# Weights split pair by pair, the second batch's x in halves, and the last group's closing norm in halves

## The diff under test

Weights: six pieces of one pair each (256 columns) instead of one of six pairs (1536 columns). On ScalarE the piece of pair 2 stays in step 0 where the large one stood, and the pieces of pairs 3 to 7 go to the ends of steps 0 to 4; on VectorE pair 2 stays at the end of step 0, and pairs 3 to 7 go behind the first two row minima of steps 1 to 5. The second batch's x: two pieces of 512 columns instead of one of 1024; ScalarE does them at the ends of steps 3 and 4, VectorE in steps 4 and 5. TensorE waits for its pair's weights in each step up to 6. Closing norm: the last expert's combination, the statistics, the root, the scaling and the store of the last group run for two halves of two blocks.

```diff
-        X_PARTS = [slice(0, HALF), slice(HALF, T), slice(T, B * T)]
-        W_PARTS = [slice(0, 2 * P), slice(2 * P, 4 * P), slice(4 * P, PAIRS * 2 * P)]
+        X_PARTS = [slice(n * HALF, (n + 1) * HALF) for n in range(B * T // HALF)]
+        W_PARTS = [slice(n * 2 * P, (n + 1) * 2 * P) for n in range(PAIRS)]
...
-                    if s in (0, 1):
+                    if 0 <= s < PAIRS - 1:
                         pe.wait_ge(w_low_ready, s + 3)
                     if s == PAIRS - 1:
                         pe.wait_ge(x_low_ready, len(X_PARTS))
...
@@ scalar, in step s
                 exponentials(s, 7)
-                if s == 2:
-                    split_x(2)
                 if has(s, "k"):
                     high(s + 1, "q")
                     high(s + 1, "k")
...
                 for i in BLOCKS_AT[1:]:
                     exponentials(s, i)
+                if s + 3 < PAIRS:
+                    split_w(s + 3)
+                if s in (3, 4):
+                    split_x(s - 1)
...
@@ vector, in step s
                 minimum(s, (7,), 7)
+                if 3 <= s + 2 < PAIRS:
+                    split_w(s + 2)
+                if s in (4, 5):
+                    split_x(s - 2)
                 minimum(s, (6,), 6)
                 invert_sums(s, 7)
-                if s == 2:
-                    split_x(2)
                 if has(s, "k"):
                     low(s + 1, "q")
                     low(s + 1, "k")
...
@@ sync
+        for h in range(2):
+            sp.wait_ge(final_ready, GROUPS + h)
+            sp.dma_start(out[:, half_rows(h), :], final[:, half_rows(h), :]).then_inc(stored[LAST + h], 16)
...
@@ gpsimd
-        norm_root(nc, pool, norm4, 3, minus_half)
+        for h in range(2):
+            j = half_blocks(h)
+            pool.wait_ge(norm4["variance_ready"], LAST * GB + (h + 1) * GB // 2)
+            nc.gpsimd.tensor_scalar(shifted[:, j], moments[:, j, 1], EPS, None, ALU.add).then_inc(norm4["shifted_ready"], 1)
+            pool.wait_ge(norm4["shifted_ready"], LAST + 1 + h)
+            nc.gpsimd.tensor_tensor(inverse[:, j], shifted[:, j], minus_half[:, j], ALU.pow).then_inc(norm4["inverse_ready"], 1)
...
@@ vector, combination of the last expert
             for j in range(GB):
                 n = g * GB + j
+                if step == GROUPS * E1 - 1 and j == GB // 2:
+                    m.then_inc(expert_read, 1)
+                    statistics4_half(0)
                 m = nc.vector.scalar_tensor_tensor(y[:, n, :], output_bank[step % 2][:, j * P:(j + 1) * P],
...
+        def statistics4_half(h):
+            stats, moments = norm4["stats"][LAST % 2], norm4["moments"][LAST % 2]
+            dve.wait_ge(expert_read, GROUPS * E1 + h)
+            dve.wait_ge(final_ready, LAST - 1)
+            for j in range(GB)[half_blocks(h)]:
+                nc.vector.bn_stats(stats[:, j, :], y[:, LAST * GB + j, :]).then_inc(norm4["stats_ready"], 1)
+            dve.wait_ge(norm4["stats_ready"], LAST * GB + (h + 1) * GB // 2)
+            for j in range(GB)[half_blocks(h)]:
+                nc.vector.bn_aggr(moments[:, j, :], stats[:, j, :]).then_inc(norm4["variance_ready"], 1)
...
-        statistics4(GROUPS - 1)
-        apply4(GROUPS - 1)
+        statistics4_half(1)
+        apply4_half(0)
+        apply4_half(1)
```

More of the change, by code:

```diff
@@ L115, in softmax_attention @@
         masks = sb("masks", [P, T], BF16)
-        X_PARTS = [slice(0, HALF), slice(HALF, T), slice(T, B * T)]
-        W_PARTS = [slice(0, 2 * P), slice(2 * P, 4 * P), slice(4 * P, PAIRS * 2 * P)]
-        x_loaded = [sem(f"x_loaded{n}") for n in range(len(X_PARTS))]
+        X_PARTS = [slice(n * HALF, (n + 1) * HALF) for n in range(B * T // HALF)]
+        W_PARTS = [slice(n * 2 * P, (n + 1) * 2 * P) for n in range(PAIRS)]
+        x_loaded = [sem(f"x_loaded{n}") for n in range(3)]
         w_loaded = sem("w_loaded")
@@ L169, in _ @@
             sp.dma_start(w_parts[:, 1:, :], pairs[:, 1:, :]).then_inc(w_rest_loaded, 16)
-            sp.dma_start(x_raw[:, X_PARTS[2]], x_t[P:2 * P, :]).then_inc(x_loaded[2], 16)
+            sp.dma_start(x_raw[:, T:], x_t[P:2 * P, :]).then_inc(x_loaded[2], 16)
             sp.dma_start(wo[:, :, :], w_o).then_inc(w_o_loaded, 16)
@@ L310, in split_x @@
             def split_x(n):
-                act.wait_ge(x_loaded[n], 16)
+                act.wait_ge(x_loaded[min(n, 2)], 16)
                 nc.scalar.activation(x_hi[:, X_PARTS[n]], x_raw[:, X_PARTS[n]], ACT.Copy).then_inc(x_high_ready, 1)
@@ L1399, in rows, with half_rows, half_blocks @@
         return slice(g * GB, (g + 1) * GB)
+    LAST = GROUPS - 1
+    def half_rows(h):
+        return slice(LAST * GB + h * GB // 2, LAST * GB + (h + 1) * GB // 2)
+    def half_blocks(h):
+        return slice(h * GB // 2, (h + 1) * GB // 2)
     def two(name, shape, dt=F32):
@@ L1465, in mixture_of_experts @@
     final_ready = sem("final_ready")
-    stored = [sem(f"stored{g}") for g in range(GROUPS)]
+    stored = [sem(f"stored{n}") for n in range(GROUPS + 1)]
     norm4 = norm_buffers(sb, sem, "norm4")
     def sync_program(sp):
-        for g in range(GROUPS):
+        for g in range(LAST):
             sp.wait_ge(final_ready, g + 1)
             sp.dma_start(out[:, rows(g), :], final[:, rows(g), :]).then_inc(stored[g], 16)
-        for g in range(GROUPS):
-            sp.wait_ge(stored[g], 16)
+        for h in range(2):
+            sp.wait_ge(final_ready, GROUPS + h)
+            sp.dma_start(out[:, half_rows(h), :], final[:, half_rows(h), :]).then_inc(stored[LAST + h], 16)
+        for n in range(GROUPS + 1):
+            sp.wait_ge(stored[n], 16)
     def gpsimd_program(pool):
@@ L1491, in gpsimd_norms @@
         norm_root(nc, pool, norm4, 2, minus_half)
-        norm_root(nc, pool, norm4, 3, minus_half)
+        shifted, moments, inverse = (norm4[name][LAST % 2] for name in ("shifted", "moments", "inverse"))
+        for h in range(2):
[4 more added lines that the diff above has]
+            nc.gpsimd.tensor_tensor(inverse[:, j], shifted[:, j], minus_half[:, j], ALU.pow).then_inc(norm4["inverse_ready"], 1)
     def turn_x3(pe, g):
@@ L1775, in statistics4, with apply4_half @@
             norm_statistics(nc, dve, norm4, g, y[:, rows(g), :])
+        def statistics4_half(h):
[7 more added lines that the diff above has]
+                nc.vector.bn_aggr(moments[:, j, :], stats[:, j, :]).then_inc(norm4["variance_ready"], 1)
+        def apply4_half(h):
+            moments, inverse = norm4["moments"][LAST % 2], norm4["inverse"][LAST % 2]
+            dve.wait_ge(norm4["inverse_ready"], LAST + 1 + h)
+            for j in range(GB)[half_blocks(h)]:
+                n = LAST * GB + j
+                m = nc.vector.tensor_scalar(final[:, n, :], y[:, n, :], moments[:, j, 0:1], inverse[:, j:j + 1],
+                                            ALU.subtract, ALU.mult)
+            m.then_inc(final_ready, 1)
         def apply4(g):
```

## The program it belongs to

```python
def _L0_attn_ref(x, W_K, W_Q, W_V, W_O):          # x: 2 x 1024 x 128
    k = jnp.einsum('ahe,bce->bach', W_K, x)
    q = jnp.einsum('ahe,bce->bach', W_Q, x)
    v = jnp.einsum('ahe,bce->bach', W_V, x)
    scores = jnp.einsum('bach,baCh->bacC', k, q)
    masked = jnp.tril(scores) - 10000000000.0 * (1.0 - mask)
    attn = jax.nn.softmax(masked / np.sqrt(d_head), axis=-1)
    z = jnp.einsum('bach,bacC->baCh', v, attn)
    ...
x = _layernorm(x + _L0_attn_ref(...))
x = _layernorm(x + _L0_ffn_ref(...))
x = _layernorm(x + _L1_attn_ref(...))
x = _layernorm(x + _L1_ffn_ref(...))              # mixture of 8 experts; its norm is the closing one
```

## Baseline

| | us |
|---|---|
| time, median of 3 runs (607.86 to 608.19) | 608.06 |
| time of the profiled execution | 608.07 |
| its span in the trace | 606.2 |
| TensorE matmul busy (93% of the span) | 565.1 |
| ScalarE busy (73%) | 443.2 |
| VectorE busy (71%) | 430.1 |
| GpSimd busy (26%) | 157.3 |
| mean granted TensorE clock, share of full | 0.988 |

### One profiled run, no edit

How to read it: one execution, slowest core, us unless ns; L and a number is a source line. 1 busy time by engine, 2 the same in 40 slices (tenths; PEclk the granted TensorE clock), 3 DMA queues, 4 the chain that set the end, 5 groups by cost and what they waited for, 6 DMA issues and landing times. The chain is left out here.

```text
span 606.2 us, 12090 instructions
## 1 busy us (share of the span) xinstructions
PE 565.1 (93%) x4395; PEld 337.1 (56%) x4395; DVE 430.1 (71%) x1219; ACT 443.2 (73%) x794; POOL 157.3 (26%) x344
## 2 busy tenths in 40 slices
PE   6899999999999999999997999799999899999992
PEld 5565566566656655665554498633433333377882
DVE  4677766776676677667676437857787777778886
ACT  5777877878787878787878515489999999943440
POOL 0021111111111111112111132164765544432024
PEclk9999999999999999999999999989999999999997
DMA  6000000000000000000000040200000000000001
GB/s 212 1 1 2 0 1 2 2 1 2 0 2 2 1 2 1 1 2 2 1 2 1 1 136 2 71 2 1 2 2 2 1 1 2 2 2 2 1 2 69
DMA packets 4730, 8.14 MB, mean 13 GB/s; under 512 B 928, under 2 KB 3008, under 8 KB 4672
## 3 DMA queue, kind: packets, MB, share of 16 engines
q1 hardware_dynamic: 4672, 7.38, 3.7%
HBM read 6.33 MB, written 1.05 MB: 12 GB/s over the span
## 5 line engine op out<-in xcount | busy, mean ns | idle before, releaser
L302 ACT ACTIVATE a_e<-a_e,a_min 128x1024 f32<-128x1024 f32 (+7 forms) x256 | 195.3, 765 | 36.2 <-DVE a_min L365 35.4
L365 DVE CUSTOM_DVE_ANT_0 a_e<-psum,a_masks 128x1024 f32<-128x1024 f32 (+7 forms) x256 | 179.9, 754 | 42.0 <-PE psum L214 42.0
L229 PE MATMUL psum<-a_e,a_vs 128*64 128x512 f32 (+3 forms) x768 | 143.6, 501 | 6.3 <-POOL a_vs L436 5.5
L1033 ACT ACTIVATE z_t<-psum 128x1024 f32<-128x1024 f32 x144 | 134.5, 1047 | 6.9 <-PE psum L861 6.6
L436 POOL TENSOR_TENSOR a_vs<-a_v,a_rec 128x128 f32<-128x128 f32 x128 | 52.5, 411 | 295.0 <-DVE a_rec L373 205.3
L229 PEld LDWEIGHTS psum<-a_e,a_vs 128*64 128x64 f32 x768 | 47.5, 136 | 82.6 <-issue 43.7
L956 PE MATMUL psum<-z_t,m_v 128*32 128x512 f32 (+3 forms) x832 | 77.2, 471 | 3.1 <-DVE z_t L1204 1.6
L214 PE MATMUL psum<-a_qh,a_kh 64*128 64x384 f32 (+3 forms) x384 | 73.8, 379 | 1.8 <-DVE a_min L365 1.3
L214 PE MATMUL psum<-a_qh,a_kl 64*128 64x384 f32 (+3 forms) x384 | 66.5, 339 | 0.0
L214 PE MATMUL psum<-a_ql,a_kh 64*128 64x384 f32 (+3 forms) x384 | 66.3, 339 | 0.0
L214 PEld LDWEIGHTS psum<-a_qh,a_kh 64*128 64x128 f32 x384 | 36.3, 184 | 39.0 <-DVE a_min L365 20.5
(11 more groups left out here) (172 smaller groups left out, 802.0 us busy)
## 6 DMA issues: line engine op xcount, KB each, us to landing
m_work<-in_x_rows SPq DMA_DIRECT2D x2, 512.0 KB, 6.3
z_t<-in_w SPq DMA_DIRECT2D x2, 512.0 KB
out<-z_t SPq DMA_DIRECT2D x4, 256.0 KB, 2.0
z_t<-in_w_kq SPq DMA_DIRECT2D x1, 896.0 KB, 8.1
z_t<-in_x_t SPq DMA_DIRECT2D x2, 256.0 KB, 3.5
z_t<-in_w_v SPq DMA_DIRECT2D x1, 512.0 KB, 5.4
z_t<-in_x_t SPq DMA_DIRECT2D x1, 512.0 KB, 8.9
wo<-in_w_o SPq DMA_DIRECT2D x1, 512.0 KB, 9.5
```

The source lines that it names most:

```text
L229: m = pe.matmul(z_acc[h * DH0:(h + 1) * DH0, c0:c1], v_scaled[i][:, h, :], e[h][i][:, c0:c1], start=(PLACE[i] == 0), stop=True, skip_group ...
L302: nc.scalar.activation(e[h][i][:, :], e[h][i][:, :], ACT.Exp, bias=row_min[:, h, i:i + 1], scale=-1.0, accum_out=row_sum[:, h, i:i + 1]).t ...
L365: nc.vector.tensor_tensor_reduce(e[h][i][:, :], scored(s, what, i, h), masks[:, T - w:T], 1.0, LARGEST, ALU.add, ALU.min, row_min[:, h, i: ...
L1033: nc.scalar.activation(a[n % RING1][:, 2 * pair:2 * pair + 2, 0:width_of(t)], slot_of(s, t, pair), ACT.Sigmoid, scale=4.0 * DH1 ** -0.5).t ...
```

## A guess before measuring

The prediction took TensorE to bound the first attention, where about 1.6 us would go; with 0.3 us for the closing chain and 0.3 us for the store, about 2.2 us together, it forecast 605.8 us, range 604.8 to 607.1 us.

## On the chip

The edit hardly moved the run time (-0.34%).

| | before | after |
|---|---|---|
| time, median of 20 runs each, side by side | 607.95 us | 605.18 us |
| lowest to highest | 605.01 to 609.25 | 604.12 to 607.56 |
| time of the profiled execution | 608.07 | 606.40 |
| its span in the trace | 606.2 | 604.6 |
| mean granted TensorE clock in it | 0.988 | 0.986 |

The ratio is 0.9966, with a 95% interval of 0.9953 to 0.9979: 0.34% of 607.95 is 2.07 us less, between 1.28 and 2.86. The two medians lie 2.77 us apart, which is another estimate from the same runs and lies inside that interval. The forecast was 605.8 us, from 604.8 to 607.1, faster.

The account below looks back on a forecast made before the run.

Parts of the forecast that it names:

- The whole sum: Whole kernel: about 1.6 us from the first attention plus 0.3 us chain and 0.3 us store at the end, about 2.2 us.
- Step 0, where the wait for the copy was to give 1.05 us: First attention, step 0: a 256-column copy of about 0.42 us instead of 1.48 us brings the exponentials about 1.05 us sooner.
- the 0.35 us that was to remain: First attention, step 0: TensorE's wait of 1.40 us for the scaled values shrinks to about 0.35 us.
- Step 2, where the wait for the low part of q was to give 0.53 us: First attention, step 2: TensorE's 0.53 us wait, put down to VectorE's 1.23 us subtraction of x, goes.
- The pieces of the splits land in idle time and make no new wait: First attention: new pieces fit where engines wait for TensorE, ScalarE 1.56 us at a step's end, VectorE 2.02 us behind first minima.
- the largest load: First attention: a weight piece (0.42 us) plus half of x (0.63 to 0.69 us), about 1.1 us in either place.
- 0.3 us for the chain: Closing norm: with halves, the first root runs under the second half's combination and statistics; 0.3 us saved.
- 0.3 us for the store: End of the kernel: the last store is half as large; 0.3 us saved.
- the second root: Closing norm, second half: its root can hardly begin sooner than now and may start a little later.
- two blocks of scaling: Closing norm: only two blocks of scaling stand behind the second root, about 0.55 us less.
- The rival: First attention: pieces delay exponentials 0.6 us in steps 1 to 5, costing 3 us, about 608.9 us; slower by over 0.2%: 0.03.

## Afterwards

### Why the prediction was right

The main cause of the gain is one copy that no longer stands in the way: ScalarE copied 1536 columns of weights in 1.48 us in step 0 of the first attention, between the row minima and the exponentials that the weighed sum of the same step needs, and TensorE, which bounds this stage, stood 1.40 us for it. With a copy of 0.41 us there it stands 0.33 us, and step 0 is 1.12 us shorter. With the split of these weights put back in one piece and all else kept, the 1.40 us and the 1.12 us returned; with the copy uncut but moved to the end of the step, the wait was gone entirely. TensorE's granted clock was 1.00 through this stage in all traces, so it has no part in these numbers.

The whole sum was 2.2 us, and the measured ratio gives 2.07 us, between 1.28 and 2.86. Step by step:

- **Step 0, where the wait for the copy was to give 1.05 us.** The wait fell by 1.07 us, the step by 1.12 us. The reasoning (a shorter copy moves all the exponentials behind it, and the wait shrinks by as much) held, as did the 0.35 us that was to remain.
- **Step 2, where the wait for the low part of q was to give 0.53 us.** The wait vanished and the step is 0.64 us shorter. With the second batch's x split in one piece again the wait returned at 0.54 us and the step at 21.26 us, as before. The prediction blamed VectorE's subtraction of x alone. The rows say that ScalarE's copy of x weighed more: it stood ahead of the high part of q and delayed the low part by about 0.95 us, the subtraction by another 0.23 us (an estimate from the starts of these instructions before and after). Both moved together in the change and in the test.
- **The pieces of the splits land in idle time and make no new wait.** TensorE waits for none of them, and behind the largest load ScalarE still idles 0.90 us and VectorE 1.19 us. This step nevertheless missed something: VectorE paused for 0.33 us in step 3, ahead of a row minimum and with nothing in the profile that held it, and step 3 grew by 0.32 us. Nobody waited for a piece there. The pause appears at the same row minimum in the two kernels with all pieces at these places (the changed one, and the one with the closing norm whole again), in step 7 in the one whose x was split in one piece in step 2, and not at all in the other three traces, one of them of the kernel before. In the three traces with the pause a load of instructions (the profile's queue 14) starts 0.6 us behind its end; in the kernel before such a load starts 1.1 us behind the start of the same row minimum, without a pause. What makes the pause was not tried and stays open.
- **The closing norm, 0.3 us for the chain and 0.3 us for the store.** The sum was right (7.48 us became 6.84), its two terms were not; that they made up for each other is luck. The chain from the last combination to the last scaling fell from 5.02 to 4.45 us, by 0.57. As forecast, the second root began a little later (0.26 us) and two blocks of scaling took 0.51 us less; not forecast was that the root of two columns takes 0.71 us instead of 1.04 for four. The store brought only about 0.1 us: behind the last scaling stood 2.46 us before and 2.39 after, and stores of half the bytes landed in 1.9 us instead of 2.0.

For transfers issued by GpSimd, the Trainium skill (DMA: Bandwidth & Descriptors, "Anatomy of one DMA — SWDGE (gpsimd) path") puts about 2.0 us down to a part that does not scale with the size and adds the bytes over the bandwidth. These stores are issued by SyncE; that their landing hardly changed with the size, 2.0 us for 256 KB and 1.9 us for 128 KB, agrees with a large fixed part, but the whole landing is about as long as the fixed part alone of the other path.

The rival, that pieces in every step delay the exponentials by 0.6 us in each of steps 1 to 5 and cost 3 us, did not occur: steps 1, 3, 4 and 5 together are 0.45 us longer, 0.32 of them with the pause. The parts that the traces show, 1.12 us in step 0, 0.64 in step 2 and 0.64 in the closing norm, less 0.32 in step 3 and 0.11 in the other steps, make 1.97 us, within the interval of the timed gain. That the timed 2.07 us comes so close to it is in part luck, as the interval is far wider than the gap. The profiled executions differ by 1.6 us: in the one after the change TensorE's granted clock was lower between 380 and 400 us (0.83 against 0.91), which cost 1.07 us there behind identical waits, while its first row minimum came 0.32 us sooner; the remaining 0.38 us lies between the attention and the closing norm, where the change touches nothing, and stays unexplained.

### What to carry to other kernels

Before a large piece of side work is cut up, look at what stands right behind it in its engine's program: here 1.48 us of copying cost TensorE 1.40 us ahead of the exponentials, and no wait at the end of the step, where the engine idled anyway. Moved whole into the idle times, the same work left the attention 0.71 us shorter than in pieces with one piece left in the old place; 0.31 us of that are the last wait in step 0, and 0.24 us a pause that did not occur. At the end of this program, halving a chain of short operations shortened most of them (the root from 1.04 to 0.71 us, the scaling from 1.11 to 0.60), but hardly the last store.

### What the runs showed of the hardware

- The mean granted clock of TensorE varied between 0.985 and 0.991 over twenty runs of one unchanged program, and the times went with it, 606.4 to 607.56 us at 0.985 and 0.986, and 604.12 to 605.2 us from 0.988 on. The Trainium skill (TensorE: Matmul & The Clock Gate, "What's actually happening") says that the point where the clock changes varies from run to run of the same kernel; the scatter of these means fits that, though only one run of each kernel shows where its clock changed. Differences of half a microsecond are therefore read from step lengths in the traces rather than from two single times.
- A root (power) on GpSimd took 1.04 us for 128x4 and 0.71 us for 128x2 elements: half of the columns saved a third. The addition ahead of it took 0.23 us for either.
- VectorE's pause of 0.33 us that the profile attributes to nothing stood in step 3 in two traces, and in step 7 in the one whose x was split whole in step 2. In the changed kernel step 3 took back 0.32 us of the 2.4 that the three parts gave.
